# Two 64-row products side by side, one norm a slot later, and more constant products in a vision tower

**Profiler page.** One profiled execution on the slowest core, in us unless ns is written; L12 is line 12 of the kernel. 1 busy time (PEld: TensorE's weight loads), 2 busy tenths in 40 slices (PEclk: granted clock), 3 DMA queues, 4 the chain that ended last, 5 costly groups with the idle time before them and its releaser, 6 DMA issues.

```text
span 533.1 us, 10823 instructions
## 1 busy us (share of the span) xinstructions
PE 470.1 (88%) x3914; PEld 447.0 (84%) x3914; DVE 333.0 (62%) x1006; ACT 275.6 (52%) x626; POOL 274.2 (51%) x342
## 2 busy tenths in 40 slices
PE   3878998989899987797998899689999999999993
PEld 2867977978898986797888789588999999899992
DVE  4445357546566755677856687688956697565541
ACT  4344446564666365665558556475456534534330
POOL 0735533254436332763866599784765166334331
PEclk9989799699899988899999999999999999999998
DMA  8900010400020014000205054010300030003000
GB/s 314 391 1 1 1 41 2 146 2 1 17 79 1 1 37 160 1 2 8 87 2 164 15 166 144 0 38 24 101 19 1 2 106 17 1 2 104 18 2 17
DMA packets 21926, 29.77 MB, mean 56 GB/s; under 512 B 7296, under 2 KB 17352, under 8 KB 21360
## 3 DMA queue, kind: packets, MB, share of 16 engines
q1 hardware_dynamic: 21872, 29.07, 16.6%
HBM read 28.07 MB, written 0.99 MB: 55 GB/s over the span
## 4 chain that ended last, share of the span: by engine, by line
PE 50%; DVE 18%; ACT 11%; issue 7%; POOL 4%; DVEq 0%; POOLq 0%; ACTq 0%
PE banks L222 20%; ACT xn L287 4%; PE banks L664 4%; DVE z_raw L1724 2%; PE banks L640 2%; PE banks L1937 2%; PE banks L1933 2%; PE banks L1938 2%; PE banks L1935 2%; PE banks L1934 2%; PE banks L1837 2%; DVE score_max_recip L550 2%; ACT zh L1311 1%; PE banks L650 1%; DVE h L1636 1%
## 5 line engine op out<-in xcount | busy, mean ns | idle before, releaser
L1115 POOL TENSOR_TENSOR z<-z_raw,zh 128x296 fp32r<-128x296 f32 x136 | 111.9, 824 | 177.9 <-ACT zh L1311 177.9
L1311 ACT ACTIVATE zh<-z_raw 128x296 fp32r<-128x296 f32 x136 | 60.6, 445 | 68.9 <-DVE z_raw L1724 68.6
L1711 DVE TENSOR_TENSOR z_raw<-gates,banks 128x296 f32<-128x296 f32 (+1 forms) x88 | 40.3, 458 | 43.0 <-PE banks L222 34.5
L1306 ACT ACTIVATE banks<-banks 128x296 f32<-128x296 f32 x72 | 29.0, 403 | 50.5 <-PE banks L222 50.4
L222 PE MATMUL banks<-xh,gate_up_high 128*128 128x296 f32 x144 | 46.5, 323 | 3.1 <-DVE z_raw L1724 1.7
L1303 ACT ACTIVATE banks<-banks,pack 128x296 f32<-128x296 f32 x64 | 30.6, 478 | 24.3 <-PE banks L222 24.2
L222 PE MATMUL banks<-xl,gate_up_high 128*128 128x296 f32 x144 | 43.1, 299 | 0.0
L222 PE MATMUL banks<-xr,gate_up_low 128*128 128x296 f32 x144 | 43.1, 299 | 0.0
L222 PE MATMUL banks<-xr,gate_up_high 128*128 128x296 f32 x144 | 43.0, 299 | 0.0
L222 PE MATMUL banks<-xh,gate_up_low 128*128 128x296 f32 x144 | 42.9, 298 | 0.0
L222 PE MATMUL banks<-xh,big 128*128 128x296 f32 x128 | 35.1, 358 | 5.6 <-DVE z_raw L1724 5.1
(11 more groups left out here) (272 smaller groups left out, 1551.7 us busy)
## 6 DMA issues: line engine op xcount, KB each, us to landing
gates<-gate_rows_of_chunks SPq DMA_DIRECT2D x68, 148.0 KB, 4.0
gate_up_low_raw<-in_w_ffn SPq DMA_DIRECT2D x9, 512.0 KB, 4.6
big_raw<-in_w_ffn SPq DMA_DIRECT2D x3, 1024.0 KB, 14.5
big_raw<-in_patches SPq DMA_DIRECT2D x3, 888.0 KB, 10.7
down_low_raw<-in_w_ffn SPq DMA_DIRECT2D x9, 128.0 KB, 4.6
mid_raw<-in_w_att SPq DMA_DIRECT2D x1, 1152.0 KB, 7.3
mid_raw<-in_patches SPq DMA_DIRECT2D x2, 444.0 KB, 4.1
out<-h SPq DMA_DIRECT2D x4, 222.0 KB
```

The source lines that it names most:

```text
L1115: pool.tensor_tensor(zl[:, s % RING1], zg[:, s % RING1], zh[:, s % RING1].bitcast(F32), ALU.subtract).then_inc(low_done, 1)
L1306: act.activation(gate_bank(s), gate_bank(s), ACT.Silu).then_inc(activated, 1)
L1311: act.activation(zh[:, s % RING1], zg[:, s % RING1], ACT.Copy).then_inc(high_done, 1)
L1711: dve.tensor_tensor(z[q:q + n], gates[e][q:q + n], banks[q:q + n, UP, 0:NT], ALU.mult).then_inc(times_up_done, 2 * n // 128)
```

**Old kernel.**

| | before |
|---|---|
| median of 3 runs | 535.66 us (535.61 to 536.77) |
| the profiled execution's own time | 534.93 us |
| its span | 533.1 us |
| TensorE matmul (PE) busy | 470.1 us, 88% |
| VectorE (DVE) busy | 333.0 us, 62% |
| ScalarE (ACT) busy | 275.6 us, 52% |
| GpSimd (POOL) busy | 274.2 us, 51% |
| mean granted TensorE clock | 0.96 |

**Reference program.**

```python
g = silu(einsum('bsd,edh->bseh', x, w_gate))      # 8 experts, 192 hidden features each
u = einsum('bsd,edh->bseh', x, w_up)
expert_out = einsum('bseh,ehd->bsed', g * u, w_down)
routed = einsum('bse,bsed->bsd', dense_g, expert_out)
shared = silu(x @ ws_gate) * (x @ ws_up) @ ws_down   # 768 hidden features
return alpha * shared + (1 - alpha) * routed
```

**Change tried.** Gate's and up's low rest products are no longer issued inside their five-product passes. Each pass has four products, and after both come two products of 64 rows: gate's with rows 0 to 63, up's with rows 64 to 127. For the second, ScalarE copies the high part of the rest into rows 64 to 127 of `pq_h` or `pq_l`, rows that were zero. Products of the low weights with the low part of the rest are left out. In `F2`, the step in which ScalarE norms the input goes from slot 2 to slot 3. Five calls of `keep_busy`, 22 products in all, are added in the first chunks.

```diff
-    def rest_act(act, n, u, bank):
+    def rest_act(act, n, u, bank, swapped=None):
         act.wait_ge(PREP["t1"].sem, PREP["t1"].at(n, 1))
+        if swapped is not None:
+            act.activation(swapped, banks[64:128, bank, 0:NT], ACT.Copy)
         act.activation(parts(u)[2], banks[:, bank, 0:NT], ACT.Copy).then_inc(PREP["rh"].sem, 1)
...
-        rest_act(act, n, u, MC)
+        rest_act(act, n, u, MC, None if u is None else (pq_h, pq_l)[u][64:128, 0:NT])
...
-    F2 = plan(copy=3, post=4, added=4, f_stats=1, f_offset=2, f_main=4, f_rest=5, feat=(7, 8, 9), sums=(8, 9, 10),
+    F2 = plan(copy=3, post=4, added=4, f_stats=1, f_offset=3, f_main=4, f_rest=5, feat=(7, 8, 9), sums=(8, 9, 10),
...
+                u, outs = c % 2, (gate_bank(s), banks[:, UP, 0:NT])
+                weights = [groups[t // 2].gate_up(t % 2, k) for k in range(2)]
                 for k in range(2):
                     if k and s > NF:
                         pe.wait_ge(times_up_done, 2 * (s - NF))
-                    split_pass(pe, banks[:, UP, 0:NT] if k else gate_bank(s), groups[t // 2].gate_up(t % 2, k),
-                               (xh[:, c % 2], xl[:, c % 2], xr[:, c % 2])).then_inc(hidden_done, 1)
+                    H, L, RH, _ = weights[k]
+                    pe.matmul(outs[k], H, xh[:, u], start=True, stop=False)
+                    pe.matmul(outs[k], L, xh[:, u], start=False, stop=False)
+                    pe.matmul(outs[k], RH, xr[:, u], start=False, stop=False)
+                    pe.matmul(outs[k], H, xl[:, u], start=False, stop=False)
+                for k in range(2):
+                    r = slice(64 * k, 64 * k + 64)
+                    pe.matmul(outs[k], weights[k][3][r], xr[r, u] if k == 0 else (pq_h, pq_l)[u][r, 0:NT], start=False, stop=True).then_inc(hidden_done, 1)
...
             pe.wait_ge(const_in, N_CONST)
+            keep_busy(5, 3, True)
             turn_pe(pe, n_early(0), xn1, T_BANK)
+            keep_busy(6, 3, True)
             tok(2, 0)
...
             pe.wait_ge(maps, 9)
+            keep_busy(4, 3, True)
             for j in range(NJ):
                 u_pe(pe, 0, j)
...
             pe.wait_ge(sum_cols, 2 + NP)
+            keep_busy(4, 3, True)
             probs_pe(pe, 0, 0)
             turn_pe(pe, n_early(1), xn1, T_BANK)
+            keep_busy(3, 3, True)
             probs_pe(pe, 0, 1)
```

**Predicted.** TensorE was taken as the bound where the change mostly acts. Gains of 6 us (pairs), 2 (later norm) and 2 (constant products), less 1 for ScalarE's extra copies, made 9 us: 526.5 us, between 520 and 532.5.

**Outcome.** Change in run time: +1.2%.

The changed kernel takes 541.44 us (median of 20 runs, 535.04 to 545.41), the kernel before 534.43 us (20 runs, 529.65 to 540.28). The ratio is 1.0116, with a 95% interval of 1.0086 to 1.0146: about 6 us slower. The ratio compares the means of the executions in the faster of two states, while the medians of all are 7.0 us apart. The profiled execution of the changed kernel took 545.33 us, longer than the median. Its clock fell to 0.66 between 130 and 150 us, but the kernel before has a like stretch (0.74 between 90 and 110 us), and from 60 to 150 us the clock is 0.92 in both traces.

The account below looks back on a forecast made before the run.

Parts of the forecast that it names:

- TensorE is the bound in the fourth stage: Late fourth stage: products follow every 130 to 140 ns without a gap; TensorE busy 49.39 of the last 50 us.
- If the halves overlap, a pair saves 70 to 137 ns, 6 us in all: Fourth stage, 72 tiles: 5 to 9.8 us saved, counted 7, then 6 after losses where TensorE's partners set the pace.
- a second weight load: Fourth-stage pairs: if this load shows, a pair saves only about half of one 137 ns pitch, an estimate.
- A tenth of gate's delay might be waited for: All 72 tiles: gate's activation comes four products (0.55 us) later, a tenth of that waited for; part of the slow case.
- way to the slow side: Halves don't overlap, gate's delay is partly waited for, constant products outlast waits by 2 us: about 539 us; slower 0.06.
- The later norm gives 2 us: Third stage: with the norm a slot later, the copies of the sums go first; 2 us gained.
- the hole: Third stage: the norm holds ScalarE from 207.91, copies of the sums come at 210.12, and TensorE waits 3.65 us.
- the wait for the normed input: Third stage: part of the later norm's gain comes back as this wait, leaving 2 us gained.
- The constant products give 2 us, and could give 3 to 5: First 60 us: filling waits of about 1 us may hold the clock, 3 to 5 us; counted 2 as they cost time.

**Why the prediction was wrong.**

526.5 us was forecast, 9 us faster; the kernel became about 6 us slower, 541.44 us. The main cause is the change of the products' height: 72 times, TensorE goes from 128-row products to 64-row products and back, and a tile of the second mixture takes 2.31 us instead of 2.05. The pairs, their order and ScalarE's extra copies alone made the kernel 14.3 us slower (549.95 us against 535.69). The changed kernel with nothing altered but the height, back at 128 rows, was 5.7 us faster than the kernel before (529.96 us against 535.69) and had its 2.05 us a tile back: the height alone costs about 11.8 us (1.0116 against 0.9896 of the kernel before).

- *TensorE is the bound in the fourth stage.* Right, and it is the reason why the loss shows. 72 tiles at 0.26 us more make 18.7 us; 14.3 us were measured with the pairs alone. Where the difference went was not measured; some gaps may fall into time in which TensorE waited anyway (from 270 to 370 us it was busy for 86.8 us before, 89.4 us with the pairs alone).
- *If the halves overlap, a pair saves 70 to 137 ns, 6 us in all.* This is the step that failed: the term of 6 us gained was a loss. The halves overlap as assumed: both start in the same hundredth of a microsecond, and with the overlap taken away (both products in the same half) a tile took 2.44 us, 0.13 us more. What the sum put at nothing is the border on either side. For halves that overlap, the prediction priced a second weight load as the worst that could show. The trace shows a wait ahead of the pair and weight loads that no product hides, both for the pair and for the first full product behind it: from the last full product ahead to the second one behind it is 0.81 us, where three pitches (that product, the pair as one, the next) would be 0.41. So a change of height and back costs 0.40 us here and saves 0.14. The page "TensorEngine Tiling (Array Packing)" of the Trainium skill, section "Tiling Modes", says that changing the tiling mode, not just the tile, drains TensorE. The trace agrees as far as it shows it, with 0.24 and 0.33 us where the pitch is 0.14 and with loads that begin only with their own products; the ends of products are modelled in a profile, so the emptying itself is not seen. The page gives no price.
- *A tenth of gate's delay might be waited for.* The forecast's way to the slow side, about 539 us, named halves that don't overlap; they do. That 539 lies near the 541.44 measured is luck. With the delay and the four extra copies kept but 128-row products, the kernel took 529.96 us; without them 526.57 us. By the medians 3.4 us may be theirs; the intervals overlap, so this stays open.
- *The later norm gives 2 us.* The wait for ScalarE fell from 3.65 to 0.24 us, as forecast, and the gain was put somewhat too small. Compare the constant products alone with both parts together: from the start of the hole to the same product further on, it took 13.1 us (199.33 to 212.39) with the norm early and 9.8 us (202.37 to 212.19) with the norm late. So 3.2 us of that stretch are gone, the wait for the normed input already counted. What the forecast left out is the clock: with the norm early it was granted at 0.50, its lower level, from 203 to 206 us, right behind the hole, and at 1.00 there with the norm late. No run had the later norm alone.
- *The constant products give 2 us, and could give 3 to 5.* Too small: alone they gave 5.2 us (529.74 us against 534.98). The granted clock of the first 60 us rose from 0.92 to 1.00 with them. A group of small products (`sx`) that started at 92.15 us before started at 86.94 with the constant products alone, 5.2 us earlier: by then the whole gain is there.

The two gains together were 9.1 us, more than the 4 forecast; the pairs took them back and 5 us more. Between 270 and 370 us the clock was 0.91 in the changed kernel, 0.98 before; the gaps don't explain this, since it was 0.93 in the run with the products back at 128 rows and 0.97 with the pair issued twice. What does stays open.

**What to carry to other kernels.**

Running two 64-row products side by side saves a pitch, but changing the height of the products costs two borders: here 0.40 us for 0.14 us saved. If every further pair costs one pitch, as the second one did (0.13 us), at least three pairs must stand behind one another for each change of height before it pays (an estimate, from 0.40 and 0.14), and a single pair inside a stream of 128-row products is a loss. When a stream is pitch-bound, ask of a new instruction form not only how long it takes, but whether the load of its weights and of its successor's still hides under a product.

**What the runs showed of the hardware.**

- Two products in rows 0 to 63 and 64 to 127 start together (482.18 us both). The page "TensorE: Matmul & The Clock Gate" of the Trainium skill, section "Part 3: Packing small matmuls", tells of such starts some 4 ns apart; the trace agrees within its 0.01 us.
- The borders cost the same with one half in use as with two: 0.23 us ahead and 0.24 us behind the first full product, in both. The 0.24 us behind the first product and its recorded length of 0.40 us stand behind a mere wait too, in the kernel before (442.83 and 443.07 us).
- Transposes of 74 rows showed no gap ahead of them or right behind: in the trace before, four of them stood between products of 128 rows from 215.31 to 215.54 us, 0.06 us each. The first full product behind them is recorded as 0.38 us long, but so is the one behind 128-row products of 64 columns (493.56 us), so this needs no change of height.
- Twenty-two products of constants, whose results nobody reads, made the kernel 5.2 us faster; in the trace they stand in waits of about a microsecond, and the granted clock of the first 60 us rose from 0.92 to 1.00, all of it at the upper level.
- A wait of 3.67 us of TensorE (until 203.00 us, constant products alone) was followed by a granted clock of 0.50, the lower level, from 203 to 206 us.
